# Attention and mixture-of-experts layer: contexts through the maxima's double buffer, a new order of the scores and the weighted sum, an earlier k, and second-stage loads in pieces

**Trace summary.** The page is one execution under the profiler, slowest core; times in us unless marked ns, Lnnn a source line. Parts: engine busy times, 40 slices in busy tenths (PEclk is TensorE's granted clock), DMA queues, the critical chain, the costliest instruction groups (busy, mean ns, idle before and its releaser), DMA issues. The chain is left out here.

```text
span 1194.7 us, 19230 instructions
## 1 busy us (share of the span) xinstructions
PE 1079.9 (90%) x6000; PEld 432.4 (36%) x6000; DVE 903.8 (76%) x1437; ACT 752.2 (63%) x1408; POOL 406.9 (34%) x475
## 2 busy tenths in 40 slices
PE   1589999999999999999999999983999999999998
PEld 0122222222222222222222222222666566666565
DVE  3797988988988979889889889803776776766762
ACT  1068888887888878888878878881434334334332
POOL 3322334223224223322232240001455554554554
PEclk9989999999999999999999999996999999999999
DMA  3942242351441432523413414000223223223231
GB/s 91 255 105 68 50 109 63 64 107 39 90 106 40 91 78 43 115 55 63 108 46 83 107 29 82 2 2 28 115 90 151 80 89 150 80 89 150 80 122 57
DMA packets 63283, 100.67 MB, mean 84 GB/s; under 512 B 9056, under 2 KB 52832, under 8 KB 61152
## 3 DMA queue, kind: packets, MB, share of 16 engines
q1 hardware_dynamic: 63200, 99.65, 31.3%
HBM read 69.47 MB, written 30.15 MB: 83 GB/s over the span
## 5 line engine op out<-in xcount | busy, mean ns | idle before, releaser
L473 DVE TENSOR_REDUCE neg_max<-max_ps 128x2 f32<-128x1024 f32 x512 | 599.9, 1219 | 57.3 <-PE max_ps L621 54.6
L570 ACT ACTIVATE probs<-ring_ps 128x512 f32<-128x512 f32 x1024 | 541.2, 604 | 120.3 <-PE ring_ps L634 120.1
L634 PE MATMUL ring_ps<-q_rows,k_rows 50*128 50x512 bf16 x1024 | 306.5, 386 | 24.5 <-ACT probs L570 11.4
L621 PE MATMUL max_ps<-k_rows,q_rows 48*128 48x512 bf16 x1024 | 258.2, 393 | 34.7 <-DMA k_rows<-k_scratch 17.2
L646 PE MATMUL pv_ps<-probs,v_ext 128*32 128x512 f32 x2048 | 274.6, 608 | 0.7 <-ACT probs L570 0.7
L795 POOL TENSOR_TENSOR gate_wgt<-gate_act,route_all 128x512 f32<-128x512 f32 x128 | 165.3, 1299 | 136.0 <-ACT gate_act L949 114.1
L634 PEld LDWEIGHTS ring_ps<-q_rows,k_rows 50*128 50x128 bf16 x1024 | 76.3, 93 | 365.3 <-ACT probs L570 273.5
L892 DVE TENSOR_TENSOR hidden<-up_ps,gate_wgt 128x512 f32<-128x512 f32 x128 | 88.2, 690 | 105.8 <-POOL gate_wgt L795 100.1
L949 ACT ACTIVATE gate_act<-gate_ps 128x512 f32<-128x512 f32 x128 | 76.7, 599 | 132.7 <-PE gate_ps L965 129.3
L972 PE MATMUL y_ps<-hidden,w_down 128*128 128x512 f32 x256 | 130.5, 592 | 0.5 <-DVE hidden L892 0.5
L406 POOL CAST max_split<-neg_max 128x32 bf16<-128x32 f32 x32 | 6.7, 209 | 286.7 <-DVE neg_max L473 286.7
(11 more groups left out here) (107 smaller groups left out, 1067.0 us busy)
## 6 DMA issues: line engine op xcount, KB each, us to landing
route_all<-route_scratch SPq DMA_DIRECT2D x16, 2048.0 KB, 7.0
q_scratch<-q_split SPq DMA_DIRECT2D x96, 128.0 KB, 2.4
k_scratch<-k_split SPq DMA_DIRECT2D x96, 128.0 KB, 2.4
q_rows<-q_scratch SPq DMA_DIRECT2D x64, 192.0 KB, 5.2
k_rows<-k_scratch SPq DMA_DIRECT2D x64, 192.0 KB, 6.1
xin<-n_L_attn_embeddings_dram SPq DMA_DIRECT2D x16, 256.0 KB, 2.8
out_dram<-out_sb SPq DMA_DIRECT2D x16, 256.0 KB, 2.4
w_gu<-_L_ffn_gate_up_proj_dram SPq DMA_DIRECT2D x1, 1024.0 KB, 23.7
```

The lines of the kernel that those rows point to most:

```text
L473: nc.vector.reduce_max(neg_max[:, half, :, pair, t], max_ps[:, n % 2], AX.X, negate=True).then_inc(max_taken, 1)
L570: nc.scalar.activation(probs[:, u % 2, j], slot(("score", b, GH * u + j)), ACT.Exp, scale=SCALE).then_inc(probs_done, 1)
L621: last = nc.tensor.matmul(max_ps[:, n % 2, r], q_rows[b % 2][rows, half * HALF + pair, t * 128:(t + 1) * 128], k_rows[b % 2][rows, half * ...
L634: nc.tensor.matmul(slot(("score", b, GH * u + j)), k_rows[b % 2][rows, pair, t * 128:(t + 1) * 128], q_rows[b % 2][rows, pair, :], start=T ...
```

**Starting point.**

- median of three runs: 1197.43 us (1196.32 to 1207.61)
- the profiled execution: 1196.46 us, its span 1194.7 us
- TensorE busy: 1079.9 us (90%)
- VectorE busy: 903.8 us (76%)
- ScalarE busy: 752.2 us (63%)
- GpSimd busy: 406.9 us (34%)
- 20 to 40 us: TensorE busy, DMA share: 2.87 us of 20, 0.86
- 200 to 400 us: TensorE, VectorE, ScalarE busy: 192.73, 172.19, 162.53 us of 200

**Task.**

```python
def _L0_attn_ref(embeddings, w_qkv):
    result = embeddings @ w_qkv
    ...
    scores = jnp.einsum('bnqd,bnkd->bnqk', q, k) / jnp.sqrt(jnp.float32(h))
    probs = jax.nn.softmax(scores, axis=-1)
    ctx = jnp.einsum('bnqk,bnkd->bnqd', probs, v)
    return jnp.transpose(ctx, (0, 2, 1, 3)).reshape(b, s, h)

def _L0_ffn_ref(x, gate_w, gate_up_proj, down_proj):
    ...
    gate_up = jnp.einsum('th,ehq->teq', hidden, gate_up_proj)
    gate, up = jnp.split(gate_up, 2, axis=-1)
    expert_outputs = jnp.einsum('teq,eqh->teh', jax.nn.silu(gate) * up, down_proj)
    out = jnp.sum(expert_outputs * routed[:, :, None], axis=1)
    ...

x = x + _L0_attn_ref(_layernorm(x, axis=-1), L0_attn_w_qkv)
x = x + _L0_ffn_ref(_layernorm(x, axis=-1), gate_w, gate_up_proj, down_proj)
```

**Change tried.**

- A context is turned into half of one buffer of the maxima's double buffer (now `pair_ps`), no longer into the ring, a unit later than before (`T_CTX` 6, not 5), between the second score and the first maxima's score of the unit. VectorE divides it before the unit's first maximum, not between the two.
- In a unit the weighted sum of the unit before goes ahead of the third score; it stood between the third and the fourth. The copy of a group's sum on ScalarE stays where it was, between the exponentials of the third and the fourth score.
- For the first batch, k's split moves from GpSimd to VectorE and the writes of its parts to ScalarE's queue; q's and k's parts are written as each is done, not after the last. The zeroing of `v_ext` moves to GpSimd. The norm, x, q and v are made some units earlier.
- The second stage's x, one transfer of all batches, becomes one for each batch; the experts' weights come one expert at a time, after the first batch.

```diff
-    T_STATS, T_X, T_Q, T_K, T_V = -LEAD - 15, -LEAD - 12, -LEAD - 10, -LEAD - 8, -4
+    T_STATS, T_X, T_Q, T_K, T_V = -LEAD - 20, -LEAD - 17, -LEAD - 13, -LEAD - 8, -LEAD - 4
-    T_TAKE, T_CTX = 4, 5
+    T_TAKE, T_CTX = 4, 6
...
+    pairs = []
+    for g in range(BEGIN, END):
+        pairs += [("ctx", b, grp) for b, grp in contexts(g)]
+        b, u = unit_at(g, -LEAD)
+        if b is not None:
+            pairs += [("max", b, 2 * u), ("max", b, 2 * u + 1)]
+    pair_at = {job: n for n, job in enumerate(pairs)}
...
+            def wait_pair(pe, job):
+
+                if pair_at[job] >= 2:
+                    pe.wait_ge(pair_taken, pair_at[job] - 1)
...  (SyncE: q's and k's parts, each as it is done)
-                    sp.wait_ge(lo_done, b + 1)
-                    for n, j in enumerate(parts):
+                    for j in range(PARTS):
+                        sp.wait_ge(part_done[j], b + 1)
...
-                    if g == -8:
-                        sp.dma_start(x_all[:].rearrange("p (b t h) -> p b t h", b=B, t=NT),
-                                     x_v.rearrange("b p t h -> p b t h")).then_inc(x_all_in, 16)
-                        sp.dma_start(w_gu[:], gate_up_proj.rearrange("e h q -> h e q")).then_inc(moe_weights_in, 16)
...
+                    b = batch_at(g, T_LOAD_X1)
+                    if b is not None:
...
+                        sp.dma_start(x_all[:, b * S:(b + 1) * S].rearrange("p (t h) -> p t h", t=NT), x_v[b]
+                                     ).then_inc(x_all_in[b % 2], 16)
...  (VectorE)
+                    if g == T_K:
+                        split_first(k_full, k_rest, k_split, k_taken, k_hi_done, k_rest_done, k_mid_done, k_lo_done)
+                    for b, grp in contexts(g):
+                        normal_ctx(b, grp)
                     bm, um = unit_at(g, -LEAD)
                     if bm is not None:
                         take_max(bm, 2 * um)
-                    for grp in range(NG):
-                        b = batch_at(g, T_CTX + NT * grp)
-                        if b is not None:
-                            normal_ctx(b, grp)
-                    if bm is not None:
                         take_max(bm, 2 * um + 1)
...  (ScalarE, first batch only)
+                    if g == T_PUT_K:
+
+                        for j, done in enumerate((k_hi_done, k_mid_done, k_lo_done)):
+                            act.wait_ge(done, 1)
+                            for n in range(STACK // D):
+                                if K_PARTS[n] == j:
+                                    nc.scalar.dma_start(k_scratch[0, :, :, n].rearrange("r d p s -> (r d) (p s)"),
+                                                        k_split[:, j]).then_inc(k_written, 16)
...  (TensorE, the order in a unit)
                     if b is not None:
                         score(b, u, 0)
                         score(b, u, 1)
+                    for bc, grp in contexts(g):
+                        turn_context(bc, grp)
                     if bm is not None:
                         score_for_max(bm, 2 * um)
-                    if b is not None:
-                        score(b, u, 2)
                     if bw is not None:
                         weigh(bw, uw)
                     if b is not None:
+                        score(b, u, 2)
                         score(b, u, 3)
                     if bm is not None:
                         score_for_max(bm, 2 * um + 1)
```

More of the change, by code:

```diff
@@ L104, in attention_moe_kernel @@
     T_SHIFT = tuple(t + 1 for t in T_MAXT)
-    T_X1 = UNITS + 4
+    T_LOAD_X1, T_X1 = 1, UNITS + 4
+    T_WEIGHTS = UNITS + 2
     BEGIN, END = T_STATS, UNITS * (B - 1) + T_CTX + UNITS + 2
@@ L126, in side_jobs, with contexts @@
                 found.append(("maxT", batch_at(g, T_MAXT[half]), half))
-        for grp in range(NG):
-            if batch_at(g, T_CTX + NT * grp) is not None:
-                found.append(("ctx", batch_at(g, T_CTX + NT * grp), grp))
-        return found
+        return found
+    def contexts(g):
+        return [(batch_at(g, T_CTX + NT * grp), grp) for grp in range(NG) if batch_at(g, T_CTX + NT * grp) is not None]
     ring = []
@@ L198, in attention_moe_kernel @@
             ctx_out = sb("ctx_out", [128, 2, NT, H], FP32, one)
-            max_ps = ps("max_ps", [128, 2, 2, S], FP32, one)
+            pair_ps = ps("pair_ps", [128, 2, 2, S], FP32, one)
             ring_ps = ps("ring_ps", [128, RING, S], FP32, one)
@@ L205, in attention_moe_kernel @@
             moe_weights_in = sem("moe_weights_in", one)
-            x_all_in = sem("x_all_in", one)
+            x_all_in = [sem(f"x_all_in{i}", one) for i in range(2)]
             w_hi_done = sem("w_hi_done", one)
@@ L239, in attention_moe_kernel @@
             v_done = sem("v_done", one)
-            max_scored = sem("max_scored", one)
-            max_taken = sem("max_taken", one)
+            pair_ready = sem("pair_ready", one)
+            pair_taken = sem("pair_taken", one)
             max_hi_done = sem("max_hi_done", one)
@@ L251, in attention_moe_kernel @@
             ctxT_done = sem("ctxT_done", one)
-            ctx_ready = sem("ctx_ready", one)
             inv_done = sem("inv_done", one)
-            ctx_done = sem("ctx_done", one)
             x1_done = sem("x1_done", one)
@@ L277, in wait_slot, with pair_of @@
                     pe.wait_ge(v_done, b + 1)
-                elif kind == "maxT":
+                else:
                     pe.wait_ge(maxT_done, 2 * b + k + 1)
-                else:
-                    pe.wait_ge(ctx_done, NG * b + k + 1)
+            def pair_of(job):
+                return pair_ps[:, pair_at[job] % 2]
+            def wait_pair(pe, job):
+                if pair_at[job] >= 2:
+                    pe.wait_ge(pair_taken, pair_at[job] - 1)
             @block.sync
@@ L288, in load_x, with put @@
                     sp.dma_start(xin[:, b % 2], x_v[b]).then_inc(xin_in[b % 2], 16)
-                def put(split, scratch, parts, lo_done, written, b):
+                def put(split, scratch, parts, part_done, written, b):
                     if b >= 2:
@@ L294, in put @@
                             sp.wait_ge(rows_in[half], 64 * (b - 1))
-                    sp.wait_ge(lo_done, b + 1)
-                    for n, j in enumerate(parts):
-                        sp.dma_start(scratch[b % 2, :, :, n].rearrange("r d p s -> (r d) (p s)"),
-                                     split[:, j]).then_inc(written, 16)
+                    for j in range(PARTS):
+                        sp.wait_ge(part_done[j], b + 1)
+                        for n in range(STACK // D):
+                            if parts[n] == j:
+                                sp.dma_start(scratch[b % 2, :, :, n].rearrange("r d p s -> (r d) (p s)"),
+                                             split[:, j]).then_inc(written, 16)
                 def load_rows(b, half):
@@ L340, in _ @@
                     if b is not None:
-                        put(q_split, q_scratch, Q_PARTS, q_lo_done, q_written, b)
+                        put(q_split, q_scratch, Q_PARTS, (q_hi_done, q_mid_done, q_lo_done), q_written, b)
                     b = batch_at(g, T_PUT_K)
-                    if b is not None:
-                        put(k_split, k_scratch, K_PARTS, k_lo_done, k_written, b)
+                    if b is not None and b > 0:
+                        put(k_split, k_scratch, K_PARTS, (k_hi_done, k_mid_done, k_lo_done), k_written, b)
                     for half in range(2):
@@ L348, in _ @@
                             load_rows(b, half)
-                    if g == -8:
-                        sp.dma_start(x_all[:].rearrange("p (b t h) -> p b t h", b=B, t=NT),
-                                     x_v.rearrange("b p t h -> p b t h")).then_inc(x_all_in, 16)
-                        sp.dma_start(w_gu[:], gate_up_proj.rearrange("e h q -> h e q")).then_inc(moe_weights_in, 16)
-                        sp.dma_start(w_down[:], down_proj.rearrange("e q h -> q e h")).then_inc(moe_weights_in, 16)
+                    b = batch_at(g, T_LOAD_X1)
+                    if b is not None:
+                        if b >= 2:
+                            sp.wait_ge(x1_done, b - 1)
+                        sp.dma_start(x_all[:, b * S:(b + 1) * S].rearrange("p (t h) -> p t h", t=NT), x_v[b]
+                                     ).then_inc(x_all_in[b % 2], 16)
+                    if g >= T_WEIGHTS and g < T_WEIGHTS + 2 * E and (g - T_WEIGHTS) % 2 == 0:
+                        e = (g - T_WEIGHTS) // 2
+                        sp.dma_start(w_gu[:, e], gate_up_proj[e]).then_inc(moe_weights_in, 16)
+                        sp.dma_start(w_down[:, e], down_proj[e]).then_inc(moe_weights_in, 16)
+                    if g == T_WEIGHTS + 2 * E:
                         sp.dma_start(w_gate[:], gate_w).then_inc(moe_weights_in, 16)
-                sp.wait_ge(moe_weights_in, 48)
+                sp.wait_ge(moe_weights_in, 16 * (2 * E + 1))
```

(58 more changed lines are left out.)

1 line of the change is left out of this document (removed).

**Estimate beforehand.** A circle between TensorE and ScalarE was taken to set the pace, no engine being busy throughout. 64 groups losing 0.85 us each gave 1197 + 54 - 16 - 8 = 1227 us, between 1175 and 1262.

**Effect.** Slower: a run takes 3.1% more time than it did.

The changed kernel takes 1233.41 us (median of four runs, 1230.3 to 1238.54), the kernel before 1196.93 us: a ratio of 1.0308, with a 95% interval of 1.0279 to 1.0336. It is 3% slower. The profiled execution took 1235.39 us, with a span of 1233.6 us.

A forecast was written before the change was run, and what follows sets the result against it.

The forecast's parts named there:

- The circle: Plain unit of the first stage: TensorE and ScalarE wait in turn, now through two exponentials, 2.58 us, 0.1 us more.
- The copy: ScalarE's copy of a group's sum, now between the two exponentials inside the circle: some 0.45 of its 0.59 us added.
- What gives back: Contexts leaving the ring give back 0.25 us each, 16 us; turning ahead of the weighted sum costs 0.2 us.
- The sum: Whole kernel: 1197 us before, plus 54 for the groups, minus 16 for the contexts, minus 8 for the start: 1227 us.
- The start: First batch: first maxima's score some 5 us earlier, about 3 us more from a free DMA in the fill.
- The rival: First stage: VectorE's context wait, some 53 us, is the limit and goes: about 1140 us; over 1% faster, chance 0.24.

**Why the direction and the size were right, and where a term was wrong.**

The main cause of the 36.5 us is the new order in a unit (four heads, 128 keys: four scores, their exponentials, and the weighted sum of the unit before): with the third score put behind the weighted sum in the kernel before, and nothing else, it took 1222.55 us against 1196.07 us for the kernel before on the same chip, 26.5 us more; with the third score put ahead again in the changed kernel, it took 1199.28 us against 1233.41 us, 34 us less. The second cause is the context's move into the maxima's double buffer: with it back in the ring, a unit earlier, the changed kernel took 1213.87 us, 19.5 us less. Against both stands what is left of the change, mostly the earlier start: the kernel with the context in the ring (new order, all the rest changed) is 1222.55 - 1213.87 = 8.7 us faster than the one with the new order alone, and its first weighted sum starts 6.0 us earlier (62.08 and 68.03 us). The side jobs' new places and the pieces of the loads were not taken apart. The three add up by construction, 26.5 + 19.5 - 8.7 = 37.3 us, because each step starts from the kernel that the one before it ends with; that they do proves nothing further.

Point by point:

- **The circle.** The prediction said that in a plain unit (one without the copy, a turning or a side job) no engine is the limit, but a circle: weighted sum, score, exponential, weighted sum. With two exponentials in it rather than one it was to be 2.58 us. Measured: 2.61 us, and 2.39 again with the third score ahead. The unit before was taken as 2.49 us; over all plain units it is 2.43, since about half of them take 2.39 and the prediction read one of the longer kind, so the loss is 0.18, not 0.1 us. That the order lengthens a circle of TensorE and ScalarE is shown. The way that the prediction took round it isn't the one that ends last in a plain unit: with one exponential its own sum would give 1.00 + 0.43 + 0.515 + 0.12 = 2.07 us for the unit before, not 2.39. The timelines close both units through the ring of three buffers. Before, it is 1.00 us for the weighted sum, 0.43 from the fourth score's start to its exponential, 0.65 until that exponential has emptied the buffer for the next unit's third score, and 0.31 from that score to the next sum, 2.39 in all. After, it is the third score's exponential and the next unit's second score, and a maxima's score has come between that score and the sum: 1.00 + 0.42 + 0.66 + 0.53 = 2.61. The way through two exponentials ends an estimated 0.05 us earlier, so the forecast was near by a coincidence of two ways of one length. This is read from the rows; no run took a score for the maxima out of that place or gave the ring a fourth buffer.
- **The copy.** It was to add 0.45 us where it lands between the two exponentials. Measured: 3.05 against 2.59 us, 0.46, and here TensorE idles 0.37 us for the second of them, so the way through two exponentials does end last. With the copy moved one place earlier the unit took 2.81 us and the kernel 1215.46 us, 18 us less, with the same copy on the same engine.
- **What gives back: the step that failed.** A context is a group's weighted sum, which TensorE turns once in four units. The prediction let the contexts' leaving the ring give back 16 us, and charged only 0.2 us a group, 13 us, for the turning's new place: a gain of 3 us. Undone alone, the move turned out to cost 19.5 us. The double buffer holds two tiles, and a group now puts nine through it, not eight; the turning and the maxima's score behind it stand ahead of the weighted sum, inside the circle. With the new order little was left to gain there. Before, the third score waited for VectorE to empty the context's buffer of the ring (29.2 us in 100 to 700 us, at its weight load), and the weighted sum stood behind it; the new order takes the sum out from behind that score, and the units with a turning take 3.10 and 3.26 us with the context still in the ring, against 3.18 to 3.51 before. Moving the turning behind the maxima hardly helps (1228.82 us): then the next maxima's score waits for VectorE, 0.42 us in its trace, with the weighted sum behind it. So the loss stays in two places of the shared buffer and goes with the return to the ring, which also changed the place of the turning and VectorE's order; a third place wasn't tried.
- **What really gave back** were the side jobs, x, q, k and v of the next batches. What they add to the unit that they fall into fell from 3.75 to 2.07 us a batch with the new order alone, since the weighted sum no longer stands behind the third score, which has to wait until ScalarE has copied a side job's result out of the ring. Over 16 batches that is 27 us, a term that the prediction put at nothing. So the order's own loss, 8 plain units at 0.18 and 4 copies at 0.46 us a batch, some 52 us, shows as 26.5.
- **The sum, 1227 us, came within 0.5% in part by luck.** Plain units and copies were forecast at 42 us and cost 52; the contexts' move was to gain 3 us and cost 19.5; the side jobs were left out and gave back 27. Errors of 10 and 23 us on one side met 27 us on the other.
- **The start.** 8 us were expected. The first weighted sum came 6.4 us earlier, and the whole of the remaining parts made 8.7 us.
- **The rival**, that VectorE's wait for the turned context is the true limit and goes, was wrong in the plainest way: that wait did fall, from 46.5 to 22.6 us of 600, and the kernel was slower; with the context back in the ring it rose to 67.1 us, and the kernel was 19.5 us faster. That wait set no pace in these kernels; it said that TensorE came late with the context.

The Trainium skill, "Perfetto Trace Analysis", section "Identifying the Most-Contended Engine", would find the engine with the highest occupancy and optimize that one first, and adds that TensorE's busy share is no good measure of its headroom. The second half agrees with this case: shown as busy for 192.73 of 200 us, TensorE still waited for ScalarE in a plain unit of before (its third score's weight load idled 0.16 us). The first doesn't carry it: in 200 to 400 us TensorE, VectorE and ScalarE went from 192.73, 172.19 and 162.53 us to 183.16, 166.93 and 150.50 us busy while each batch got 2.53 us longer. By the rows of the units none of them alone was the limit; the circle through two of them was.

That the third score can't pass the weighted sum follows from the program's order on TensorE: in the plain unit of the timeline its row starts 1.00 us behind the sum's, and ScalarE idles 0.54 us for it. The Trainium skill, "TensorE: Matmul & The Clock Gate", section "Architectural detail: the array is 16× 32×32, not 1× 128×128", says that TensorE's queue can pull weight loads ahead of matmuls in flight, and "Step-by-step: what each phase is for" in the same page that the matmuls themselves stay in program order; in the units shown here they do.

**What to carry to other kernels.**

Where several engines work by turns and each is 75 to 95% busy, add up one circle of releases from start times, here 1.00 + 0.42 + 0.66 + 0.53 = 2.61 us, and close it for the kernel before as well, 2.39 us: a circle that gives the new time but not the old one is not yet the right one. A small ring of buffers can be part of it. Then ask of each move whether it puts an instruction into the circle or takes one out: the same copy of 0.59 us added 0.44 us to a plain unit of 2.61 us where it stood in the circle, and 0.20 us one place earlier. A wait of an engine that doesn't set the pace, as VectorE's wait for the context here, is a symptom of the circle and not a price; letting the context share the maxima's buffer shortened that wait and put two streams that had been apart behind each other. And when a change in order lengthens the circle, look for the work that the new order frees from a wait before the loss is summed up: here it gave back 27 of 52 us.

**What else the runs showed.**

The granted clock of the start has to be read with care. In 20 to 60 us the windows show 0.50 for the changed kernel, that is 1.2 GHz, and 1.00 for the kernel before, but the second batch's q projection takes the same time in both. The timeline of the changed kernel:

```profile
36.81 2.07 PE L623 MATMUL ring_ps<-xnT,w_qk 128*128 128x512 f32 x2
```

and of the kernel before:

```profile
50.06 2.07 PE L589 MATMUL ring_ps<-xnT,w_qk 128*128 128x512 f32 x2
...
330.21 1.12 PE L589 MATMUL ring_ps<-xnT,w_qk 128*128 128x512 f32 x2
```

The last row is the same work of a later batch, where the granted clock is 1.00: 1.12 us. So by their 2.07 us both kernels ran at the lower level here, and the lower level is no cost of the change, as far as these rows go. The 1.00 shown for the kernel before says nothing here: its trace holds no record of the clock before 59 us, and a stretch without a record shows as 1.00. In this stretch TensorE's scores for the maxima wait for VectorE's maxima, 1.2 us each, in both kernels.
